# Another front and other engine orders in a gated cross-attention layer with a feed-forward part

**Profiler page.** The page is one execution under the profiler, slowest core; times in us unless marked ns, Lnnn a source line. Parts: engine busy times, 40 slices in busy tenths (PEclk is TensorE's granted clock), DMA queues, the critical chain, the costliest instruction groups (busy, mean ns, idle before and its releaser), DMA issues.

```text
span 61.2 us, 1195 instructions; the slowest of 8 cores (58.4 to 61.2 us)
## 1 busy us (share of the span) xinstructions
PE 52.3 (85%) x442; PEld 41.1 (67%) x442; DVE 27.7 (45%) x120; ACT 23.2 (38%) x51; POOL 17.2 (28%) x27
## 2 busy tenths in 40 slices
PE   3989999799989996999499949369999996999920
PEld 2639626596757793877387846349798884998800
DVE  3129300505394394344985999620072554242020
ACT  0270200542539379360675293475534002332000
POOL 4305100000089289200991674900000340000000
DMA  0595999998920000000000000000000000200002
GB/s 0 171 219 132 332 323 263 336 274 300 320 80 16 0 0 0 0 0 0 0 11 0 0 0 0 0 0 16 0 0 0 0 0 0 86 0 0 0 0 86
DMA packets 2911, 4.54 MB, mean 74 GB/s; under 512 B 341, under 2 KB 1882, under 8 KB 2778
## 3 DMA queue, kind: packets, MB, share of 16 engines
q1 hardware_dynamic: 2464, 3.93, 22.6%
q10 hardware_dynamic: 442, 0.54, 2.8%
HBM read 4.21 MB, written 0.26 MB: 73 GB/s over the span
## 4 chain that ended last, share of the span: by engine, by line
PE 67%; DVE 11%; ACT 7%; DMA 6%; issue 3%; POOL 2%; DVEq 0%
PE score_bank L375 11%; PE turn_bank L304 8%; PE score_bank L284 7%; DMA col<-in_cols 6%; PE turn_bank L384 6%; PE score_bank L384 6%; PE av_bank L318 5%; PE turn_bank L232 5%; DVE masked L618 5%; ACT probsT L497 3%; PE av_bank L220 3%; PE sum_bank L214 3%; PE turn_bank L208 2%; POOL masked L738 2%; PE turn_bank L202 2%
## 5 line engine op out<-in xcount | busy, mean ns | idle before, releaser
L738 POOL TENSOR_TENSOR masked<-masked,top 128x512 f32<-128x512 f32 x12 | 12.3, 1040 | 18.6 <-DVE top L618 18.5
L618 DVE CUSTOM_DVE_ANT_0 masked<-score_bank,mask_bias 128x256 f32<-128x256 f32 x32 | 11.3, 420 | 5.5 <-PE score_bank L284 5.5
L497 ACT ACTIVATE probsT<-turn_bank 128x512 f32<-128x512 f32 x16 | 8.9, 595 | 8.6 <-PE turn_bank L304 8.6
L304 PE MATMUL turn_bank<-ident,masked 128*128 128x128 f32 x64 | 8.8, 278 | 0.2 <-POOL masked L738 0.2
L304 PEld LDWEIGHTS turn_bank<-ident,masked 128*128 128x128 f32 x64 | 7.0, 141 | 2.0 <-issue 1.3
L375 PE MATMUL score_bank<-tT,w 128*128 128x128 f32 x56 | 7.2, 280 | 1.2 <-ACT tT L501 1.2
L375 PEld LDWEIGHTS score_bank<-tT,w 128*128 128x128 f32 x56 | 6.6, 192 | 1.8 <-ACT tT L501 1.6
L318 PE MATMUL av_bank<-probsT,v_cols 128*32 128x128 f32 x128 | 4.3, 275 | 2.2 <-ACT probsT L497 2.2
L733 POOL TENSOR_TENSOR rstd<-var,minus_half 128x1 f32<-128x1 f32 x4 | 2.2, 553 | 13.2 <-DVE var L565 13.1
L509 ACT ACTIVATE hid<-score_bank,col 128x128 f32<-128x128 f32 x11 | 3.6, 367 | 5.1 <-PE score_bank L375 5.1
L318 PEld LDWEIGHTS av_bank<-probsT,v_cols 128*32 128x32 f32 x128 | 3.3, 109 | 3.1 <-issue 3.0
(11 more groups left out here) (77 smaller groups left out, 63.0 us busy)
## 6 DMA issues: line engine op xcount, KB each, us to landing
w<-in_W1T SPq DMA_DIRECT2D x1, 1024.0 KB, 11.7
w<-in_W2T SPq DMA_DIRECT2D x1, 1024.0 KB, 13.5
x_in<-in_x SPq DMA_DIRECT2D x1, 256.0 KB, 3.4
wk<-in_WkT SPq DMA_DIRECT2D x1, 256.0 KB, 3.7
mask_in<-in_mask SPq DMA_DIRECT2D x1, 256.0 KB, 5.8
wq<-in_WqT ACTq DMA_DIRECT2D x1, 256.0 KB, 7.0
ctx<-in_ctxT SPq DMA_DIRECT2D x1, 256.0 KB, 7.4
wv<-in_WvT ACTq DMA_DIRECT2D x1, 256.0 KB, 8.2
```

The source lines that it names most:

```text
L304: last = pe.transpose(dst[:, j, k, :], masked[:, i % RING, j, k * P:(k + 1) * P], ident[:, :])
L497: act.activation(probsT[:, i % RING, :, :, :], src, ACT.Exp, scale=sign / ROOT).then_inc(exp_done, 1)
L618: dve.tensor_tensor_reduce(masked[:, ring, j, :], halves(score_bank[i % STRIPS])[:, j, :], mask_bias[:, t, :], 1.0, LOWEST, ALU.add, ALU.m ...
L738: pool.tensor_tensor(masked[:, ring, :, :], masked[:, ring, :, :], top[:, ring, :].unsqueeze(2).to_broadcast([P, DUO, S]), ALU.subtract).t ...
```

**Starting point.**

| what | value |
|---|---|
| time, median of 3 (lowest to highest) | 63.12 us (63.12 to 63.77) |
| profiled execution: its time | 63.04 us |
| its span on the slowest core | 61.2 us |
| span of the eight cores | 58.4 to 61.2 us |
| granted TensorE clock, all cores | 0.967 to 1.000 |
| busy: TensorE (PE) | 52.3 us, 85% |
| busy: VectorE (DVE) | 27.7 us, 45% |
| busy: ScalarE (ACT) | 23.2 us, 38% |
| busy: GpSimd (POOL) | 17.2 us, 28% |
| chain that ended last: PE / DVE / ACT / DMA | 67% / 11% / 7% / 6% |
| DMA share, 5 to 17 us | 0.92 to 1.01 |
| DMA share, 20 to 40 us | 0.00 |

**Task.**

```python
tgt1 = layer_norm(x, g1, be1)
q, k, v = (tgt1 @ W.T + b for W, b in ((Wq, bq), (Wk, bk), (Wv, bv)))     # in 16 heads
p = softmax(q @ k.T / 4 + (1 - mask) * -1e9)                               # per head
tgt = x + (p @ v) @ Wo.T + bo
tgt = tgt + (ctx @ Wg.T + bg)                                              # the gate
tgt1 = layer_norm(tgt, g2, be2)
out = tgt + relu(tgt1 @ W1.T + b1) @ W2.T + b2
```

**Change tried.** The vectors g1, be1, bq, bk, g2, be2 and bv are loaded as seven rows, and four small products turn them into columns; the rows bo, bg and b2 come late in a load that repeats them on all partitions, and b1 comes last. The bias bv is spread by one product and added by VectorE as it copies the values; bo + bg is added to x by GpSimd into x_bias, which the residual reads. The products that opened sum_bank and v_bank are gone, and so is the turning of g1 and be1 from columns. x is loaded in two halves on two queues, ctx and wg ahead of wk and wq, wv on the other queue, the mask later. Both gates are multiplied between the transposes of x and the first queries. The first scores stand ahead of the other queries and keys, and the queries of tile 1 are computed with the second ones. In the tail, the outputs' divisions, the projections of the outputs and the second layer's products are interleaved anew.

```diff
-WARM_UP = 14
+WARM_UP = 16
...
-            sp.dma_start(x_in[:, :, :], x_t).then_inc(x_loaded, 16)
+            sp.dma_start(x_in[0:P // 2, :, :], x_t[0:P // 2]).then_inc(x_loaded, 16)
+            sp.dma_start(ctx[:, :, :], ctxT.rearrange("(p k) n -> p k n", k=NK)).then_inc(ctx_loaded, 16)
             sp.dma_start(wk[:, :, :], wkT.rearrange("(p k) n -> p k n", k=NK)).then_inc(wk_loaded, 16)
+            sp.dma_start(wv[:, :, :], wvT.rearrange("(p k) n -> p k n", k=NK)).then_inc(wv_loaded, 16)
             sp.dma_start(mask_in[:, :, :], mask_t).then_inc(mask_loaded, 16)
-            sp.dma_start(ctx[:, :, :], ctxT.rearrange("(p k) n -> p k n", k=NK)).then_inc(ctx_loaded, 16)
-            sp.dma_start(wg[:, :, :], wgT.rearrange("(p k) n -> p k n", k=NK)).then_inc(wg_loaded, 16)
             sp.dma_start(wo[:, :, :], woT.rearrange("(k p) n -> p k n", p=P)).then_inc(wo_loaded, 16)
-            sp.dma_start(w1[:, :, :], w1T.rearrange("(p k) n -> p k n", k=NK)).then_inc(w1_loaded, 16)
+            sp.dma_start(w1[:, :, :], w1T.rearrange("(k p) n -> p k n", p=P)).then_inc(w1_loaded, 16)
+            sp.dma_start(late_rows[:, :, :],
+                         rows[R_BO:R_B2 + 1, :].unsqueeze(0).to_broadcast([P, 3, D])).then_inc(late_rows_loaded, 16)
             sp.dma_start(w2[:, :, :], w2T.rearrange("(k p) n -> p k n", p=P)).then_inc(w2_loaded, 16)
+            sp.dma_start(col_b1[:, :], cols).then_inc(b1_loaded, 16)
...
-            def turn_cols():
+                    pe.matmul(av_bank[:, 0:D], blank[:, 0:P], blank[:, :], start=True, stop=True)
+            def turn_rows():
                 pe.wait_ge(ident_done, 1)
-                pe.wait_ge(cols_loaded, 16)
-                alternate = ident[:, :].rearrange("p (n k) -> p k n", k=NK)
-                gains = col[:, C_G1:C_BE1 + 2].rearrange("p (w a) -> p a w", a=2)
-                for k in range(NK):
-                    for a in range(2):
-                        pe.matmul(cols_bank[a * P // 2:(a + 1) * P // 2, 2 * k:2 * k + 2], alternate[:, k, :], gains[:, a, :],
-                                  start=True, stop=True)
                 pe.wait_ge(rows_loaded, 16)
-                for k in range(NK):
-                    last = pe.matmul(cols_bank[:, 4 + N_ROWS * k:4 + N_ROWS * (k + 1)],
-                                     row[:, :].rearrange("r (n k) -> r k n", k=NK)[:, k, :], ident[0:N_ROWS, 0:N_ROWS],
-                                     start=True, stop=True)
+                for n, channels in enumerate(("r (p k) -> r k p", "r (k p) -> r k p")):
+                    for k in range(NK):
+                        last = pe.matmul(cols_bank[:, N_TURNED * (2 * n + k):N_TURNED * (2 * n + k + 1)],
+                                         row[:, :].rearrange(channels, k=NK)[:, k, :], ident[0:N_ROWS, 0:N_TURNED],
+                                         start=True, stop=True)
                 last.then_inc(cols_turned, 1)
-            def spread_b2():
-                pe.matmul(b2_bank[:, 0:D], ident[0:N_ROWS, R_B2:R_B2 + 1].to_broadcast([N_ROWS, P]), row[:, :],
-                          start=True, stop=True).then_inc(b2_spread, 1)
-
-            def open_sums():
-
-                pe.wait_ge(ones_set, 1)
-                pe.matmul(sum_bank[:, :], ones[:, :], row[R_BO:R_BG + 1, :].unsqueeze(1).to_broadcast([2, NT, D]),
-                          start=True, stop=False, skip_group_check=True)
-
-            def open_values():
-
-                for k in range(NK):
-                    pe.matmul(halves(v_bank)[:, :, k * P:(k + 1) * P], col[:, C_BV + k:C_BV + k + 1].to_broadcast([P, P]),
-                              ident[:, :].unsqueeze(1).to_broadcast([P, NT, P]), start=k == 0, stop=False,
-                              skip_group_check=True)
+            def spread_bv():
+                pe.matmul(bv_bank[:, 0:D], ident[0:N_ROWS, R_BV:R_BV + 1].to_broadcast([N_ROWS, P]), row[:, :],
+                          start=True, stop=True).then_inc(bv_spread, 1)
...
+            def first_keys(t):
+                if t == 0:
+                    pe.wait_ge(wk_loaded, 16)
+                    pe.wait_ge(bv_copied, 1)
+                else:
+                    pe.wait_ge(xt0_done, 2)
+                    pe.wait_ge(xt1_done, 2)
+                last = project(k_bank[:, of_tile(t)], wk, 0, of_tile(t))
+                if t == 1:
+                    last.then_inc(k_ready, 1)
+            def other_queries():
                 pe.wait_ge(q_done, DUO)
-                project(q_bank[:, S:2 * S], wq, 1, slice(0, S)).then_inc(q_ready, 1)
-
-            def second_keys():
+                project(other_q_bank[:, S:S + P], wq, 0, of_tile(1))
+                project(other_q_bank[:, 0:S], wq, 1, slice(0, S)).then_inc(q_ready, 1)
+            def other_keys():
                 pe.wait_ge(k0_done, 1)
-                project(k_bank[:, S:2 * S], wk, 1, slice(0, S)).then_inc(k_ready, 1)
-
-            def late_queries():
-
-                pe.wait_ge(v_copied, 1)
-                project(late_q_bank[:, 0:P], wq, 0, of_tile(1)).then_inc(q_ready, 1)
+                project(other_k_bank[:, 0:S], wk, 1, slice(0, S)).then_inc(k_ready, 1)
...
-                                     start=False, stop=k == NK - 1, skip_group_check=True)
+                                     start=k == 0, stop=k == NK - 1)
...
             keep_warm(WARM_UP)
-            turn_cols()
-            spread_b2()
-            open_sums()
-            open_values()
+            turn_rows()
+            keep_warm(3)
             turn_x(0)
+            spread_bv()
+            gate(0)
             turn_x(1)
+            gate(1)
             first_queries()
-            first_keys()
-            second_queries()
-            scores(0)
-            second_keys()
+            first_keys(0)
+            first_keys(1)
+            scores(0, 0)
+            scores(0, 1)
+            other_queries()
+            other_keys()
             values(0)
             turn_scores(0)
-            values(1)
-            scores(1)
+            scores(1, 0)
+            scores(1, 1)
             turn_scores(1)
             turn_scores(2)
-            late_queries()
+            values(1)
             turn_scores(3)
-            gate(0)
-            apply_v(0)
+            scores(2, 0)
+            scores(2, 1)
             turn_scores(4)
             turn_scores(5)
-            gate(1)
-            scores(2)
+            apply_v(0, 0)
+            apply_v(0, 1)
             turn_scores(6)
             turn_scores(7)
-            apply_v(1)
+            scores(3, 0)
+            scores(3, 1)
+            apply_v(1, 0)
+            apply_v(1, 1)
             turn_scores(8)
             turn_scores(9)
-            scores(3)
-            project_outputs(0)
+            project_outputs(0, 0)
             turn_scores(10)
             turn_scores(11)
-            apply_v(2)
+            project_outputs(0, 1)
             turn_scores(12)
+            apply_v(2, 0)
+            apply_v(2, 1)
             turn_scores(13)
+            turn_scores(14)
             turn_normalized(0)
-            turn_scores(14)
             turn_scores(15)
+            project_outputs(1, 0)
             first_layer(0, 0)
+            apply_v(3, 0)
+            apply_v(3, 1)
             first_layer(0, 1)
-            apply_v(3)
             first_layer(0, 2)
-            first_layer(0, 3)
-            project_outputs(1)
             second_layer(0, 0)
+            project_outputs(1, 1)
             second_layer(0, 1)
             second_layer(0, 2)
+            first_layer(0, 3)
             second_layer(0, 3)
+            second_layer(0, 4)
+            second_layer(0, 5)
             turn_normalized(1)
+            second_layer(0, 6)
+            second_layer(0, 7)
             first_layer(1, 0)
             first_layer(1, 1)
+            second_layer(1, 0)
+            second_layer(1, 1)
             first_layer(1, 2)
             first_layer(1, 3)
-            second_layer(1, 0)
-            second_layer(1, 1)
             second_layer(1, 2)
             second_layer(1, 3)
+            second_layer(1, 4)
+            second_layer(1, 5)
+            second_layer(1, 6)
+            second_layer(1, 7)
...
-            act.dma_start(col[:, :], cols).then_inc(cols_loaded, 16)
-            act.dma_start(row[:, :], rows).then_inc(rows_loaded, 16)
+                                       bias=col_b1[:, m:m + 1]).then_inc(hid_done_s, 1)
+            act.dma_start(x_in[P // 2:P, :, :], x_t[P // 2:P]).then_inc(x_loaded, 16)
+            act.dma_start(row[:, :], rows[0:N_ROWS, :]).then_inc(rows_loaded, 16)
+            act.dma_start(wg[:, :, :], wgT.rearrange("(p k) n -> p k n", k=NK)).then_inc(wg_loaded, 16)
             act.dma_start(wq[:, :, :], wqT.rearrange("(p k) n -> p k n", k=NK)).then_inc(wq_loaded, 16)
-            act.dma_start(wv[:, :, :], wvT.rearrange("(p k) n -> p k n", k=NK)).then_inc(wv_loaded, 16)
             act.wait_ge(blank_set, 1)
```

(147 more changed lines are left out.)

107 lines of the change are left out of this document (45 added, 62 removed).

**Predicted.** The prediction took TensorE to bound the kernel almost everywhere, busy 52.3 of 61.2 us. Gains of 1.9 and 0.5 us in front, 1.2 in the middle and 0.9 at the end sum to 4.5 against 63.12: 58.6 us, range 56.7 to 61.4.

**After the run.** Faster: a run takes 5.8% less time than it did.

| what | before | after |
|---|---|---|
| time, median | 63.12 us | 60.11 us |
| lowest and highest | 63.12, 63.77 us | 59.25, 60.73 us |
| ratio to before | 1 | 0.942 (0.928 to 0.956) |
| profiled execution: its time | 63.04 us | 59.25 us |
| its span on the slowest core | 61.2 us | 57.5 us |

The change made the kernel 5.8% faster by the ratio, and 4.8% by the medians (60.11 of 63.12 us): the ratio compares only the fast executions, which leaves out two of the four after, both over 1.5% above the fastest, and keeps 59.25 and 59.94 us.

The account below looks back on a forecast made before the run.

Parts of the forecast that it names:

- 2.4 in the front: Start to first scores: 1.9 us earlier at the first queries, then 0.5 us more from moving the second queries.
- 1.2 in the middle: Middle: a gate of 0.87 us leaves the chain, late queries' ScalarE copies leave TensorE's way; 1.2 us net.
- 0.9 in the tail: End: second tile's 0.47 us copy covered by two second-layer products, first tile normalized ahead of other vector work; 0.9 us.
- this stretch loses 4.3 us and gains 2.4: 1.9 us earlier at the first queries: Front: opening products and column turning go (4.3 us), warming products and both gates come (2.4); queries 1.9 us earlier.
- I expect both before 9 us: Front loads: wq and wg, once 7.0 and 8.0 us after issue, land before 9 us with the mask later.
- the rival forecast: Front: wg again needs 8 us, first queries near 12.8 not 12.0, clock may drop; 64.2 us, chance slower 0.08.
- The 0.5 us expected from putting the scores ahead of the second queries: Before first scores: second queries' 1.13 us leave, a wait of some 0.6 us for the keys' copy comes; 0.5 us gained.
- The added work on VectorE and GpSimd: Middle: the values' copy and two additions of biases, expected to eat part of the gain, leaving 1.2 us net.

**Why the prediction came out right in its total and wrong in its front.**

The forecast was 58.6 us (56.7 to 61.4), faster, by a sum of 4.5 us: 2.4 in the front, 1.2 in the middle, 0.9 in the tail. Measured were 60.11 us in the median, 3.0 us less than before, and a ratio of 0.942, 3.7 us; the span of the slowest core lost 3.7. Direction and range held; the parts of the sum did not. From start to first scores nothing was gained, 0.8 us was lost; from first scores to the first layer 3.3 us were gained, behind it 1.35. That the total came near is luck: a front missed by 3.2 us was made good by 2.5 us more behind it than forecast.

**The main cause of the gain is that TensorE no longer idles between the first scores and the first layer (the start of the feed-forward part): 4.04 us idle there before, 0.68 after, with the same busy time (22.1 and 22.2 us).** What did it is the order of the lists, not the work taken out: as long work came into this stretch (the second queries, about 1.0 us, and one output projection, 0.67) as left it (both gates, 1.74).
- Four of the 16 attention steps make an octet. The third and fourth octets' scores are issued one stage earlier, so VectorE gets its maxima, and GpSimd its subtractions, while TensorE turns and applies older steps. This alone, put into the kernel before, took 1.87 us off the middle and made the kernel 2.9% faster (2.3% to 3.4%); taken out of the changed kernel again, in TensorE's and VectorE's lists, it lengthened the middle by 1.86 us.
- The order from step 13 on (the first tile normalized ahead of the division of its neighbour, step 14 turned ahead of the normalized tile, second-layer products put where copies are awaited) is worth 0.9 to 1.5 us ahead of the first layer and 1.35 behind it. With it undone the kernel took 64.2 us, slower than before, partly because TensorE's clock then fell behind a wait on five of the eight cores.

**The step that failed is the front: "this stretch loses 4.3 us and gains 2.4: 1.9 us earlier at the first queries".** They started 1.8 us later, at 13.79 instead of 12.00.
- The sum mixed prices at two clocks. The products taken away (1.71 and 2.00 us) were read where TensorE ran at its lower level, and there they were saved at that price. The gates were priced at 0.87 us each from the middle, at 2.4 GHz, but put into that slow stretch, where they took 2.01 and 1.10: 3.11 us instead of 1.74. Two terms stood at nothing: eight small products turn the rows where four did, 1.84 us instead of 0.94, and the second half of the turning of x now stands by itself, 0.43. Against that, a wait of 0.7 us for the copy of x, ahead of the first queries, is now covered by the second gate. From the start of this turning of rows and columns to the first queries it was 7.70 us against 7.49 before: no gain of 1.9.
- The front also started 1.58 us later (6.09 instead of 4.51), which the sum had at nothing. Two more warming products take 0.43 of it. The rest is the rows' load: queued behind half of x, it arrived at 5.96 us on the slowest core, and TensorE idled for 1.44 us (on the other cores for 0 to 1.10). Putting the rows first did not help: x then came 2 us later and the kernel was no faster (60.3 us).
- "I expect both before 9 us", said of the loads of wg and wq, was wrong too on the slowest core: wg landed at about 9.4, wq at 11.2 (issue at 2.3 and 2.7, then 7.1 and 8.5 us). It cost nothing there, as TensorE came to both later and was busy without a break from 6.09 to 13.79. So the rival forecast, that the gates would wait for wg and hold the first queries to near 12.8, did not come true in this way: only core 3 waited for wg, 0.49 us. The queries were later than it said because of the clock and the rows.

The 0.5 us expected from putting the scores ahead of the second queries came: the 1.13 us of those queries left the way and a wait of 0.67 for the keys' copy took their place. From first queries to first scores it took 2.01 us instead of 3.0; the rest is the clock, as the first queries and keys took 1.35 us instead of 1.94. So the front ended 0.8 us later at the first scores instead of 2.4 us earlier, a miss of 3.2 us.

**The middle was undersized: 1.2 us forecast, 3.27 measured.** Both gates did leave, but the work in this stretch did not shrink: the second queries came in behind the first scores, one output projection ahead of the first layer, and TensorE's busy time stayed. The idle time is what went. I listed what was moved and did not ask what TensorE waited for in the middle, though idle stretches of 0.57, 0.83, 0.83, 1.04 and 0.60 us in front of the applications, the normalized tile and the first layer stand in the trace of before. The added work on VectorE and GpSimd, expected to eat part of the gain, left TensorE 0.68 us idle in all there.

**The tail was forecast at 0.9 us and measured at 1.35**, 0.55 of it idle time that went, the rest mostly one output projection (0.67 us) that now stands ahead of the first layer.

**The gates in front pay, for another reason than I gave.** Back in the middle they made the kernel 61.8 us (ratio to before 0.980 against 0.942), 1.7 us slower by the medians and 2.4 by the ratios. Without them in front TensorE of the slowest core waits for wq until 11.3 us and works on at the lower clock until 19.6, judged by the durations of its products; the projections, scores and other queries then took up to twice as long. The Trainium skill, "TensorE: Matmul & The Clock Gate", Part 1, describes a clock gate that follows how busy TensorE has been and whose rise at the start of a kernel falls at another point from run to run. The traces agree, from core to core of one execution: in the kernel before, two of eight cores had the full clock at about 5 us and reached the first scores at 12.2 and 12.7 us instead of 14.5 to 15.1.

What stays open: the parts were undone from a working whole, so their values (1.9 us for the octets' order, 2.3 to 2.9 for the order from step 13 on, 1.7 to 2.4 for the gates' place) need not add up to 3.7; how much of the gates' place is the clock and how much the filled wait for wq was not separated; and what would be left if the rows came early without holding x back was not tried.

**What to carry to other kernels.**

Cut both traces at two or three marks that all versions share, and compare idle and busy time of the bounding engine in each stretch; a list of moved operations says little about time as long as that engine waits in the same stretch. Price a moved operation at the clock of the place it goes to, not of the place where its row was read. When engines have hand-written orders, a change in one list has to be made in the others too: with the same late scores the middle took 30 to 32 us with one list changed and under 25 with both.

**What the runs showed of the hardware.**

- A wait costs twice. Behind 2.84 us of TensorE idle, 32 small products took 1.93 us instead of 1.08 at a granted clock of 0.5 (1.2 GHz); behind 1.79 and 0.60 us, 16 products took 3.60 instead of 2.05; the clock fell there on five of eight cores, while two others had the same waits without a fall. In the kernel before, waits of 1.04 and 0.60 us with work between them left the clock at 1.00 on all cores. Which waits bring a fall was not measured further.
- The granted clock of the page can read 1.00 where TensorE is slow. In the front of the changed kernel's slowest core every slice reads 9, yet a gate took 2.01 us at 10.3, and 0.87 in the middle of the kernel before. Only cores on which the clock rose and fell again show a 5 there. Durations of equal products are the surer gauge. TensorE of core 0 of the kernel before, where the clock rose early; the same two groups read 1.91 and 2.08 us in this view of the slowest core:

```profile
5.50 1.02 PE L214 MATMUL sum_bank<-row,ones 2*128 2x512 f32 x2
6.45 1.13 PE L220 MATMUL av_bank<-ident,col 128*128 128x256 f32 x4
```

- A higher mean clock is not a faster core: those early cores have a granted clock of 0.971 and 0.967 over the span, the others 0.995 to 1.000, and are 1.8 to 2.8 us faster.
- A load of 7 KB took 4.6 us to land behind half of x on its queue, on the slowest core; ahead of it, it was there by 4.58 us, and the half of x behind it took 4.5 us instead of 3.1. Loading x in two halves on two queues did not bring x earlier: the statistics of x started at 3.53 to 4.20 us over the eight cores before and at 3.88 to 4.60 after. The Trainium skill, "DMA: Bandwidth & Descriptors", Rules for kernel authors, advises against splitting a transfer over partition halves, since both use the same engines; these times agree with that.
